# Self-attention scores in eight 32x64 array tiles over four PSUM banks, V projection last in the step, output bias added on GpSimd

## The edit

In stage A the scores of a unit are no longer four 64x64-tile matmuls of 448 columns into two PSUM banks, but eight 32x64-tile matmuls of 224 columns into four banks, four heads each; the mask matmuls that start them are eight instead of four. The block-diagonal keys on GpSimd hold four blocks instead of eight, and the maximum and the subtraction on VectorE read four banks. With banks 0 to 3 taken, the transposed probabilities of stage A go to bank 5 and the product with V goes to the second half of bank 4, in both stages. The first half of bank 4 receives the transposed `xn` and, later, V. So the product with V also waits until ScalarE has copied the transposed `xn` (`s_xtc`), and V waits until the output of that product has been copied (`s_otc`). In stage A the V projection moves behind the transposes of the first half of the probabilities, and ScalarE copies that half before it copies V. The output bias is no longer a matmul behind the projection: in both stages GpSimd adds it to the old residual ahead of time, from a row spread over all partitions. The split of biases into bf16 terms covers 128 columns instead of 384. The transpose of the experts' first bias moves from step 14 to step 18.

```diff
+        out_bias = sb("out_bias", [P, 2 * DIM])
...
+        def quarter_scores(first, last):
+            return ps[:, first * BANK:last * BANK].rearrange("p (n c) -> p n c", c=BANK)[:, :, 0:QH * SEQ].rearrange("p n (h k) -> p n h k", k=SEQ)
...
-            return ps[SPAD * h:SPAD * (h + 1), FRONT * BANK + 2 * P:FRONT * BANK + 3 * P].rearrange("p (c d) -> p c d", d=HD)
+            return ps[SPAD * h:SPAD * (h + 1), FRONT * BANK:FRONT * BANK + P].rearrange("p (c d) -> p c d", d=HD)
...
-        PT_BANK, OT_BANK, FRONT, ROUTER, QKV, TAIL = 2, 3, 4, 5, 6, 7
+        FRONT, ROUTER, QKV, TAIL, SPARE = 4, 5, 6, 7, 3
+        OT = 2 * P
+        def pt_bank(r):
+            return 5 if r < PAIRS else 2
...
+            def quarter_row_scores(par):
+                for g in (0, 2, 1, 3):
+                    for b in range(2):
+                        lanes = slice(SPAD * (g // 2), SPAD * (g // 2 + 1))
+                        nc.tensor.matmul(ps[SPAD * b:SPAD * (b + 1), g * BANK:g * BANK + QH * SEQ], identb[lanes, lanes], mask[lanes, 0:QH * SEQ],
+                                         start=True, stop=False, skip_group_check=True)
+                for b in range(2):
+                    for g in range(4):
+                        lanes = slice(QH * HD * g, QH * HD * (g + 1))
+                        last = nc.tensor.matmul(
+                            ps[SPAD * b:SPAD * (b + 1), g * BANK:g * BANK + QH * SEQ], qkt[lanes, par, SPAD * b:SPAD * (b + 1)],
+                            kbd[lanes, par, b, 0:QH, :].rearrange("p h k -> p (h k)"),
+                            start=False, stop=True, skip_group_check=True)
+                last.then_inc(s_sc, 1)
+            def transpose_probs(r, h):
                 for m in range(HP // 2):
-                    last = nc.tensor.transpose(bank(PT_BANK, m * P, (m + 1) * P),
+                    last = nc.tensor.transpose(bank(pt_bank(r), m * P, (m + 1) * P),
...
+            def values(u, r):
+                par = r % 2
+                src, wv = (xt[:, 1 - par, :], wqkv[:, 2 * DIM:3 * DIM]) if in_a(r + 1) else (xt[:, in_ctx(u + 1), :], wx[:, 4, :])
+                half_d = DIM // 2
+                wait(pe, s_otc, u)
+                for b in range(2):
+                    at = FRONT * BANK + b * half_d
+                    for h in range(2):
+                        last = nc.tensor.matmul(ps[SPAD * h:SPAD * (h + 1), at:at + half_d], src[:, SPAD * b:SPAD * (b + 1)],
+                                                wv[:, half_d * h:half_d * (h + 1)], start=True, stop=True)
+                last.then_inc(s_v, 1)
...
-                if 0 <= r < UNITS:
+                if in_a(r):
+                    quarter_row_scores(par)
+                if in_b(r):
                     both_scores(par)
...
-                    transpose_probs(1)
+                    transpose_probs(r - 1, 1)
...
-                    nc.tensor.matmul(to, yt[:], wx[:, 5, :] if a else wproj, start=True, stop=False)
-                    nc.tensor.matmul(to, onesb[:], bias_rows[:, (1 + a) * DIM:(2 + a) * DIM], start=False, stop=True).then_inc(s_op, 1)
+                    nc.tensor.matmul(to, yt[:], wx[:, 5, :] if a else wproj, start=True, stop=True).then_inc(s_op, 1)
                 if 0 <= r - 1 < UNITS:
                     pe.wait_ge(s_pt, u * 2)
                     pe.wait_ge(s_vbd, u * 2)
+                    if r + 2 < UNITS:
+                        pe.wait_ge(s_xtc, u + 3)
                     wait(pe, s_otc, u - 1)
                     for half in range(2):
                         for b in range(2):
                             for g in range(4):
-                                at = OT_BANK * BANK + half * P + SPAD * b
+                                at = FRONT * BANK + OT + half * P + SPAD * b
...
-                if 0 <= r + 1 < UNITS:
-                    src, wv = (xt[:, 1 - par, :], wqkv[:, 2 * DIM:3 * DIM]) if in_a(r + 1) else (xt[:, in_ctx(u + 1), :], wx[:, 4, :])
-                    half_d = DIM // 2
-                    for b in range(2):
-                        at = FRONT * BANK + 2 * P + b * half_d
-                        for h in range(2):
-                            last = nc.tensor.matmul(ps[SPAD * h:SPAD * (h + 1), at:at + half_d], src[:, SPAD * b:SPAD * (b + 1)],
-                                                    wv[:, half_d * h:half_d * (h + 1)], start=True, stop=True)
-                    last.then_inc(s_v, 1)
+                if 0 <= r + 1 < UNITS and not in_a(r):
+                    values(u, r)
...
-                    transpose_probs(0)
+                    transpose_probs(r, 0)
+                if in_a(r):
+                    values(u, r)
...
-                act.dma_start(brow[LANES * n:LANES * n + 4, 0:DIM], io["biases"][:, 2 * DIM:].rearrange("o (m d) -> (o m) d", d=DIM)).then_inc(s_bias, 16)
-                act.dma_start(brow[LANES * n:LANES * n + 1, DIM:], io["biases"][:, 0:2 * DIM]).then_inc(s_bias, 16)
+                act.dma_start(brow[LANES * n:LANES * n + 4, :], io["biases"][:, 2 * DIM:].rearrange("o (m d) -> (o m) d", d=DIM)).then_inc(s_bias, 16)
+            act.dma_start(out_bias[:], io["biases"][:, 0:2 * DIM].partition_broadcast(P)).then_inc(s_out_bias, 16)
...
                     exp_half(u, 1)
+                if in_a(r):
+                    keep_probs(u, r, 0)
                 if 0 <= r + 1 < UNITS:
                     if r + 1 == 0:
                         act.wait_ge(s_pset, 7)
...
                     wait(act, s_pv, u)
                     for h in range(2):
                         nc.scalar.copy(value_block(1 - par, h), value_bank(h)).then_inc(s_vbd, 1)
-                if 0 <= r < UNITS:
-                    keep_probs(u, 0)
+                if in_b(r):
+                    keep_probs(u, r, 0)
...
-            def find_max(u):
+            def find_max(u, r):
                 dve.wait_ge(s_sc, u + 1)
+                if in_a(r):
+                    nc.vector.reduce_max(top[:], quarter_scores(0, 4), AX.X).then_inc(s_max, 1)
+                    return
...
-            def less_max(u, h):
+            def less_max(u, r, h):
                 dve.wait_ge(s_max, u + 1)
                 wait(dve, s_exp, u * 2 + (h - 1))
+                if in_a(r):
+                    nc.vector.tensor_tensor(shifted[:, h, :, :].rearrange("p (n h) k -> p n h k", h=QH), quarter_scores(2 * h, 2 * h + 2),
+                                            top[:, h, :].rearrange("p (n h) -> p n h", h=QH).unsqueeze(3).broadcast_to([P, 2, QH, SEQ]),
+                                            ALU.subtract).then_inc(s_sub, 1)
+                    return
...
+                    dve.wait_ge(s_biased, u - 1)
                     dve.wait_ge(s_op, u - 1)
                     n = u - 2 if in_a(r - 2) else u - (2 + PAIRS)
                     old, new = (x0, x1) if in_a(r - 2) else (x1, x2)
...
-                nc.gpsimd.tensor_tensor(kbd[:, 1 - par, :, :, :], keys.unsqueeze(2).broadcast_to([P, 2, HH, SEQ]),
-                                        headsel.unsqueeze(1).unsqueeze(3).broadcast_to([P, 2, HH, SEQ]), ALU.mult).then_inc(s_kbd, 1)
+                nc.gpsimd.tensor_tensor(kbd[:, 1 - par, :, 0:QH, :], keys.unsqueeze(2).broadcast_to([P, 2, QH, SEQ]),
+                                        quartersel[:].unsqueeze(1).unsqueeze(3).broadcast_to([P, 2, QH, SEQ]), ALU.mult).then_inc(s_kbd, 1)
...
+                    if r == 0:
+                        pool.wait_ge(s_out_bias, 16)
+                    pool.wait_ge(s_xn, u + 1)
+                    n, old, at = (u, x0, 0) if in_a(r) else (u - PAIRS, x1, DIM)
+                    nc.gpsimd.tensor_tensor(old[:, n, :], old[:, n, :], out_bias[:, at:at + DIM], ALU.add).then_inc(s_biased, 1)
```

More of the change, by code:

```diff
@@ L29 @@
 HP = HEADS // 2
+QH = HEADS // 4
 VW = 16
@@ L64, in build @@
         maskf = early[:, P + HH:]
+        quartersel = sb("quartersel", [P, QH])
         identb = sb("identb", [P, P], BF16)
@@ L104, in build @@
         TERMS, LANES = 3, 32
-        brow = sb("brow", [P, 3 * DIM])
+        brow = sb("brow", [P, DIM])
+        out_bias = sb("out_bias", [P, 2 * DIM])
         pick_of = sb("pick_of", [P, 4])
-        bhigh = sb("bhigh", [P, 3 * DIM], BF16)
-        brest = sb("brest", [P, 2, 3 * DIM])
-        bias_rows = sb("bias_rows", [P, 3 * DIM], BF16)
+        bhigh = sb("bhigh", [P, DIM], BF16)
+        brest = sb("brest", [P, 2, DIM])
+        bias_rows = sb("bias_rows", [P, DIM], BF16)
         bias_pick = sb("bias_pick", [P, BANK], BF16)
@@ L262, in build @@
         s_pick = sem("s_pick")
+        s_out_bias, s_biased = sem("s_out_bias"), sem("s_biased")
+        s_quarter = sem("s_quarter")
         s_keys, s_spread, s_blank = [sem(f"s_keys{n}") for n in range(2)], [sem(f"s_spread{n}") for n in range(2)], sem("s_blank")
@@ L543, in fill @@
                 if r in (UNITS, UNITS + 1):
-                    keep_busy(2, FRONT)
+                    keep_busy(2, SPARE)
             def both_scores(par):
@@ L558, in both_scores @@
```

(34 more changed lines are left out.)

## The program it belongs to

```python
# x: (32, 56, 128); ctx: (32, 1500, 128), of which only the first 56 rows are read; 16 heads of 8
def self_attention(x):
    q, k, v = split(x @ W_attn + b_attn)
    att = softmax(causal(q @ k.T / sqrt(8)))
    return att @ v @ W_proj + b_proj
def cross_attention(x, ctx):                 # window of 64 covers every earlier row
    q, k = rope(x @ q_w.T + q_b) * 8 ** -0.5, rope(ctx @ k_w.T + k_b)
    return softmax(causal(q @ k.T)) @ (ctx @ v_w.T + v_b) @ o_w.T + o_b
x = x + self_attention(layernorm(x))
x = x + cross_attention(layernorm(x), ctx)
x = x + top2_of_8_experts(layernorm(x))      # D 128, F 512, exact gelu
```

## The kernel as it stood

| what | number |
|---|---|
| kernel, median of 3 runs | 295.1 us |
| the profiled execution | 293.89 us, span 292.2 us |
| granted TensorE clock, mean | 0.97; 1.00 from 18 to 200 us |
| PE busy 40 to 60 us (stage A) | 19.57 of 20.00 us |
| PE busy 120 to 140 us (stage B) | 18.64 of 20.00 us |
| scores matmul L554, 64x448 f32, 8 records a step | 0.92 us for the eight together |
| bias matmul L645, 128x128 bf16, one a step | 219 ns each |
| V projection L684 | 0.45 us a step |
| starts of the reduction L874 in stage A | 23.28, 28.14, 32.99, 37.84 us |
| transposes of `ot` (L587) in stage B | 102.91 and 108.33 us |

### Its profile

The page is one execution under the profiler, slowest core; times in us unless marked ns, Lnnn a source line. Parts: engine busy times, 40 slices in busy tenths (PEclk is TensorE's granted clock), DMA queues, the critical chain, the costliest instruction groups (busy, mean ns, idle before and its releaser), DMA issues. The chain is left out here.

```text
span 292.2 us, 10292 instructions
## 1 busy us (share of the span) xinstructions
PE 247.6 (85%) x3184; PEld 196.9 (67%) x3200; DVE 204.1 (70%) x775; ACT 182.3 (62%) x532; POOL 156.6 (54%) x193
## 2 busy tenths in 40 slices
PE   5979999999999999999898987757999999999000
PEld 5756766666766767766576764646998999999000
DVE  5477877777777778898898977766896466664061
ACT  2368787878776666858667586545565666666000
POOL 7688644444453133137584564564687655455261
PEclk9999999999999999999999999999999999999755
DMA  6996300000004453332533332012233222220292
GB/s 156 271 345 187 130 1 0 0 0 0 10 16 112 134 151 87 99 81 91 159 108 100 98 98 82 24 50 69 65 97 107 79 67 64 64 63 28 63 254 63
DMA packets 26140, 26.84 MB, mean 92 GB/s; under 512 B 7585, under 2 KB 19541, under 8 KB 26100
## 3 DMA queue, kind: packets, MB, share of 16 engines
q1 hardware_dynamic: 22166, 20.71, 25.4%
q0 software_dynamic: 2304, 3.98, 3.9%
q10 hardware_dynamic: 1630, 1.65, 2.0%
HBM read 19.27 MB, written 7.78 MB: 93 GB/s over the span
## 5 line engine op out<-in xcount | busy, mean ns | idle before, releaser
L1179 POOL DMA_INDIRECT expert_slots<-rows,slot x32 | 32.1, 1004 | 29.2 <-DVE slot L1024 18.6
L1301 POOL DMA_INDIRECT expert_out<-outrow,dest x35 | 34.8, 994 | 22.8 <-DVE weight L1135 14.4
L764 ACT ACTIVATE probs<-shifted 128x448 f32<-128x448 f32 x64 | 36.9, 577 | 15.7 <-DVE shifted L879 15.1
L562 PE MATMUL ps<-early,probs 128*128 128x128 f32 x256 | 40.5, 281 | 2.5 <-ACT probs L764 2.1
L874 DVE TENSOR_REDUCE top<-ps 128x16 f32<-128x896 f32 x32 | 34.9, 1090 | 8.6 <-PE ps L554 8.4
L879 DVE TENSOR_TENSOR shifted<-ps,top 128x448 f32<-128x448 f32 x64 | 39.4, 618 | 2.0 <-DVE top L874 0.2
L848 ACT ACTIVATE hidt<-ps,w_now 128x128 f32<-128x128 f32 x140 | 40.1, 376 | 0.1
L769 ACT COPY pt<-ps 128x512 f32<-128x512 f32 x64 | 37.4, 585 | 3.9 <-PE ps L562 0.8
L726 PE MATMUL ps<-xgt,w_now 128*128 128x128 f32 x280 | 38.0, 279 | 0.7 <-ACT xgt L842 0.4
L1255 POOL TENSOR_TENSOR rstd<-vareps,neghalf 128x1 f32<-128x1 f32 x32 | 17.8, 556 | 37.9 <-DVE vareps L936 36.8
L744 PE MATMUL ps<-w,hidt 128*128 x280 | 37.5, 277 | 0.0
(11 more groups left out here) (181 smaller groups left out, 521.0 us busy)
## 6 DMA issues: line engine op xcount, KB each, us to landing
kbd<-key_blocks SPq DMA_DIRECT2D x16, 448.0 KB, 3.4
w<-in_w SPq DMA_DIRECT2D x1, 2048.0 KB, 9.3
later_rows<-expert_slots SPq DMA_DIRECT2D x25, 65.0 KB, 1.8
context<-in_ctx SPq DMA_DIRECT2D x32, 28.0 KB
key_blocks<-y SPq DMA_DIRECT2D x2, 448.0 KB, 2.9
key_blocks<-qkt SPq DMA_DIRECT2D x32, 28.0 KB
y<-expert_out SPq DMA_DIRECT2D x4, 224.0 KB
y<-expert_out ACTq DMA_DIRECT2D x4, 224.0 KB
```

The lines of the kernel that those rows point to most:

```text
L562: last = nc.tensor.transpose(bank(PT_BANK, m * P, (m + 1) * P), probs[:, h, 2 * m:2 * m + 2, :].rearrange("p h k -> p (h k)"), ident)
L764: nc.scalar.activation(probs[:, h, :, 0:SEQ], shifted[:, h, :, :], ACT.Exp).then_inc(s_exp, 1)
L1179: nc.gpsimd.indirect_dma_start(slots, bass.IndirectOffsetOnAxis(ap=slot[:, ring, 2 * n + rank:2 * n + rank + 1], axis=0), rows[:, ring, n, ...
L1301: nc.gpsimd.indirect_dma_start(ybuf, bass.IndirectOffsetOnAxis(ap=dest[:, n:n + 1], axis=0), outrow[:, n, :], None, bounds_check=2 * YROWS ...
```

## A guess before measuring

The prediction took TensorE's program order to set the pace where the change acts. Its terms, 295.1 - 1.4 - 0.8 + 2.4 - 0.3, gave 295.0 us, lowered to 294.6 us, with a range of 291.5 to 298.0 us.

## Timing with the edit

Run time went up by 3.2%.

The changed kernel takes 304.8 us (median of 4 runs, 304.13 to 306.72) against 295.1 us before, a ratio of 1.0315 with a 95% interval of 1.0241 to 1.0389. That is slower by 9.7 us. The profiled execution took 304.78 us with a span of 303.1 us and a mean granted clock of 0.950; before, it took 293.89 us with a span of 292.2 us at 0.970. The profiled execution of before is thus 1.2 us shorter than that kernel's median, and the two spans differ by 10.9 us, somewhat more than the medians.

The account below looks back on a forecast made before the run.

Parts of the forecast that it names:

- V's place in stage A: Stage A: the V projection (0.45 us), which filled the time until the exponential, now stands behind it; step shrinks about 0.1 us.
- The gain of the smaller tiles: Stage A scores: eight tiles of half the columns end about 0.37 us earlier, moving the reduction up only about 0.2 us.
- The wait in stage A: Stage A: the product with V waits for the copy of `xn`, giving back 0.16 to 0.25 us a step.
- The wait in stage B: Stage B: new wait costs about 0.27 us a step; router steps absorb it, leaving some 9 steps, 2.4 us.
- the sum: Whole kernel: 295.1 - 1.4 (stage A) - 0.8 (key blocks) + 2.4 (stage B wait) - 0.3 (last steps) = 295.0 us.
- the lost bias matmul: Stage B: the removed bias matmul (219 ns) stood in a wait for the probabilities' copy, so it gives nothing.
- The 0.3 us that it was to give in the last steps: Last steps: they lose a bias matmul on the path, -0.3 us.
- The key blocks on GpSimd: In front of the first scores: GpSimd's key blocks halve from 1.69 us, saving 0.8 us once.
- The strongest way to the other side: Wait paid in all 14 steps of stage B, stage A gains nothing as V is fully exposed: 298.0 us; slower 0.41.
- The likeliest time: Whole kernel: 294.6 us, put slightly below the 295.0 us sum because stage A has more that can move up.

## Afterwards

### Why the prediction was wrong

The prediction was 294.6 us (291.5 to 298.0), slightly more likely faster than slower. The kernel takes 304.8 us, 9.7 us more than before. The outcome has no single term; in the two profiles, whose spans differ by 10.9 us, it is 4.1 us in steps 13 to 30 (nearly all of stage B), 1.7 us in steps 1 to 13 (stage A), 1.3 us in the first step and 3.8 us behind the last reduction. The largest cause that is shown and belongs to the change itself is the reuse of one PSUM bank: the product with V must wait until the transposed `xn` has been copied out of it. With the product's old bank put back from step 16 on, and so without that wait there, the kernel took 301.0 us (1.0163 of the kernel before on the same chip, against 1.0315 for the whole change), and its profile was 2.4 us shorter in stage B. With only the wait added to the kernel before, that kernel took 304.65 us against 296.8 us, a ratio of 1.030; steps 1 to 30 of its profile were 7.8 us longer. The second cause is the V projection's new place behind the exponential: alone it took the kernel before to 300.15 us, a ratio of 1.010.

**The failed step: V's place in stage A.** The forecast said that the V projection would stand behind the exponential, and yet that a step shrinks by 0.1 us. Its own terms do not give that: 0.2 us gained by the smaller tiles and 0.16 to 0.25 us lost by the wait add up to about nothing, and V's place had no figure at all. A step grew by 0.14 us. With V's place changed alone, a step in the hardware loop, in which 8 steps of stage A run, took 5.15 us instead of 4.88; the steps written out ahead of it and behind it took 4.96 us. In the loop, from the exponential's start to the transposes of probabilities it is 0.63 us instead of 0.93, but from there to the transposes of `ot` 0.96 us instead of 0.39: V's 0.38 us and 0.2 us more, in which the array changes its tile shape twice. The gain of the smaller tiles was nearly as said: with them, with V's new place and without the wait, a step in the loop took 4.99 us instead of 5.15, so 0.16 us, where 0.2 us had been forecast, as VectorE's small operations end just ahead of the reduction. The scores themselves fell by 0.29 us and not by 0.37, and the mask matmuls ahead of them grew by 0.1 us (0.32 instead of 0.21 us to the scores' start). From the third to the 14th reduction the parts are: V's place alone 2.4 us more than before; the smaller tiles (with the bias) take back 1.7 us; the wait adds 0.9 us; together 1.6 us, and the changed kernel has 1.7.

**The wait in stage A: its size was right only outside the loop.** The forecast charged 0.16 to 0.25 us a step. It is 0.22 us in the steps written out (5.03 against 4.81 us without the wait), but 0.04 us in the loop (5.03 against 4.99), and 0.34 us in the loop when V stands at its old place. With V behind the exponential there is a second chain through VectorE, ScalarE and V, and in the loop it is as long as the one through the product, so taking one away leaves the other. The forecast had nothing for that second chain.

**The wait in stage B: right in kind, its size short, its sum right by luck.** The forecast took 0.27 us a step from the distance between the copy's end and the product's start, plus a hand-over, on 9 steps, 2.4 us. The steps from 15 to 18 grew by 0.43 to 0.47 us, because the product starts 0.25 us behind the end of the copy, where it had started 0.06 us behind the copy of the probabilities. Four steps from 16 on paid 0.47 us and a last one 0.4, since router steps hid the rest as forecast. The Trainium skill gives the reason for such a wait ("PSUM — Partial Sum Buffer", section "PSUM bank collisions raise a hardware error"): TensorE writing and another engine reading one bank in the same 32 partitions collide even at other columns, so they must be kept apart by semaphores. No run here shows a collision.

**Steps 13 to 30 have 1.65 us more that the sum did not have.** 0.7 us of it came in steps 13 to 15, the last of stage A, and stayed there when the old bank was put back from step 16 on. The product waited there for the copy of `xn` too, 0.64 us in both kernels; with the bias moved alone these steps took no more than before, and with the wait alone 1.4 us more. So this part is most likely the wait again, in steps that the forecast took to shrink by 0.1 us each. The forecast gave the bias on GpSimd no cost: with the bias moved alone, steps 13 to 30 took 0.6 us more, on router steps. The step in which the transpose of the experts' bias now stands grew by another 0.3 us (5.75 instead of 5.43 us with the product's old bank back); this move was not tried alone. That the lost bias matmul gives nothing in stages A and B was right: with the bias moved alone the steps kept 4.88 and 5.42 us. The 0.3 us that it was to give in the last steps do not show: the last two reductions are 5.75 us apart, before 5.74 us.

**The key blocks on GpSimd: no gain.** They fell from 1.69 to 0.93 us and the scores ended 0.7 us earlier, but the first reduction came only 0.05 us earlier: VectorE took the statistics of the next unit first, and these started at 13.17 us, when the rows of `x` were in (before, they started at 11.18 us). The 0.8 us of the sum took the key blocks alone for the limit.

**The granted clock was left out altogether.** Between 14 and 16 us TensorE was busy for 0.47 us instead of 1.17, since V no longer fills the wait for the exponential; then the clock stood at 0.63 and 0.51 for 4 us, near the 1.2 GHz level, and the first step took 5.53 instead of 4.21 us. With V's place alone changed it took 6.09 us at 0.58, and with the idle stretch of the changed kernel filled by matmuls it took 4.43 us at 1.00. Every profile with V in its new place and this stretch unfilled shows the fall, and the profiles with V in its old place (with the wait alone, with the bias moved alone, and before) stay at 1.00 there.

**Behind the last reduction the cause stays open.** That stretch took 113.7 instead of 109.9 us. TensorE was idle for 1.42 us behind step 31, the clock fell to 0.59 and again to 0.50 from 210 to 213 us. Filling the gaps there kept the clock up until 205 us, then it fell all the same, and the stretch took 112.9 us. But the fall is not peculiar to the change. With V's place alone changed, nothing behind the last reduction differs from the kernel before, and the stretch took 114.0 us; with the wait alone, 112.2 us. The same wait of 1.27 us that left the clock at 1.00 before (186.89 us, the matmul behind it took 0.33 us) stood there with V's place alone changed (190.48 us), and the matmul behind it ran slower (0.47 us). The windows of that run show the two falls:

```profile
190.00:200.00 10.00, 7.94 (x106) 6.94 (x106) 5.09 (x34) 4.70 (x10) 3.99 (x6) 0.83 0.04 13
200.00:210.00 10.00, 6.76 (x44) 5.93 (x43) 5.61 (x37) 4.22 (x15) 5.59 (x7) 0.70 0.37 84
```

Of the kernel before only one execution has its timeline here, and on another chip it ranged from 293.3 us at a mean clock of 0.970 to 297.4 us at 0.947. So how much of the 3.8 us is the change's is not shown.

The strongest way to the other side, 298.0 us, was that the wait is paid in all 14 steps of stage B and that V's place takes the whole gain of stage A (its terms add up to 297.8 us). It was the right pair, and it fell short by the larger hand-over of the wait, the changes of tile shape and the clock. The likeliest time was even put 0.4 us below the sum, because stage A had more that could move up; stage A got longer.

### What to carry to other kernels

Count a PSUM bank given away as a new dependence between instructions: whoever shares the bank with a copied tile waits for that copy, here 0.47 us a step in a stage whose scores the change did not touch. Before work is moved behind a wait, look at what it filled: V's 0.45 us was free while TensorE waited for the exponential; behind it, it cost 0.27 us a step in the loop and, in the first step, the clock. Add up each cycle of a software pipeline by itself, since taking away a wait gains only down to the next longest cycle, here from 5.03 to 4.99 us in the loop. And before a difference is explained, look whether a run that leaves that part of the code alone shows it too, as the stretch behind the last reduction did.

### What was unexpected of the hardware

With the new wait, in the changed kernel as with the wait alone, the first weight load of the product with V started 0.22 to 0.26 us behind the end of the copy of `xn`, and in step 1 of the changed kernel 0.11 us behind it. In the kernel before, the q/k projection that waited for the same copy in step 0 started 0.05 us behind it (14.12 + 0.27, then 14.44). Why they differ was not tried.

Where the tile shape changed, 0.17 us of idle time put down to "issue" stood ahead of the first weight load of the mask, of the 32x64 scores and of V behind the transposes, three times a step instead of once:

```profile
PEld ps L584 <- issue: 1.2, 7, 0.2
PEld ps L609 <- issue: 1.2, 7, 0.2
PEld ps L579 <- issue: 1.2, 7, 0.2
```

These are waits of the changed kernel from 40 to 75 us (total us, times, longest). The Trainium skill states that changing the tiling mode drains TensorE ("TensorEngine Tiling (Array Packing)", section "Key Properties"); these rows agree with it.

Steps inside the hardware loop were 0.18 to 0.19 us longer than the same steps written out, with V's place alone changed (5.15 against 4.96 us) and with the changed kernel freed of the wait (4.99 against 4.81 us); in the latter 0.11 us of it lay between the reduction and the first subtraction (1.23 against 1.12 us). In the kernel before, where TensorE sets the pace, it was 4.85 and 4.93 us in turn inside the loop and 4.85 to 4.91 us outside; in the changed kernel it was 5.03 us inside, once it had settled, and 4.98 to 5.04 us outside.
